# Graph attention: T's low parts from VectorE to GpSimd, V before x on ScalarE, another order in the head

### Which function is being tuned?

```python
# x (128, 128, 512) float32, adj (128, 128, 128) int32; W, Wq, Wk (512, 512)
output = einsum('bni,io->bno', x, W)
q, k   = einsum('bni,io->bno', x, Wq), einsum('bni,io->bno', x, Wk)
alpha  = einsum('bno,bmo->bnm', q, k)
alpha  = softmax(maximum(alpha, 0) * (adj != 0), axis=1)
y      = layernorm(x + einsum('bnm,bmo->bno', alpha, output), axis=-1)   # eps 1e-5
```

### Which lines change?

Both low parts of T of every group are now made on POOL, one semaphore counts them all, and DVE's `split_t` is gone. Per pair, POOL waits for `c_lo_late` (DVE's two splits of q's second half) before it splits x of the odd group, and then goes straight through both parts of x and the first of T; the second of T comes ahead of the third element. ACT copies V of an element before it copies x or T, and spreads the four copies for the even group over four elements (4 to 7) instead of two. In the head w is loaded before x of group 1, ACT interleaves its copies in another order, S's low parts go from DVE to POOL, x of group 1 is split on DVE between the first elements, and x of group 2 on POOL.

```diff
--- before.py
+++ after.py
@@ -171,7 +171,6 @@
         t_sum_done = sem("t_sum_done")
         t_hi_done = sem("t_hi_done")
         t_lo_done = sem("t_lo_done")
-        t_lo_odd = sem("t_lo_odd")
         product_done = sem("product_done")
         p1_copied = sem("p1_copied")
         u2_done = sem("u2_done")
@@ -232,17 +231,13 @@
 
         def wait_x_lo(eng, g, part):
 
-            if g in (1, 2):
-                eng.wait_ge(x_lo_early, 2 * (g - 1) + part + 1)
+            if g == 1:
+                eng.wait_ge(x_lo_early, part + 1)
             else:
-                eng.wait_ge(x_lo_done, 2 * max(g - 2, 0) + part + 1)
+                eng.wait_ge(x_lo_done, 2 * max(g - 1, 0) + part + 1)
 
         def wait_t_lo(eng, g, part):
-
-            if g % 2 and g > 1:
-                eng.wait_ge(t_lo_odd, g - 3 + part + 1)
-            elif g > 0:
-                eng.wait_ge(t_lo_done, (g if g > 1 else 0) + part + 1)
+            reached(eng, t_lo_done, 2 * (g - 1) + part + 1 if g else 0)
 
 
         def block_of(tile, s, h):
@@ -306,8 +301,8 @@
             for c in range(CH):
                 sp.dma_start(wqk_raw[:, c, :], wqkT[c, :, :]).then_inc(wqk_loaded[c], 16)
             load_xT(0)
+            sp.dma_start(w_raw[:, :, :].rearrange("p c n -> p (c n)"), w).then_inc(w_loaded, 16)
             load_xT(1)
-            sp.dma_start(w_raw[:, :, :].rearrange("p c n -> p (c n)"), w).then_inc(w_loaded, 16)
             load_adj(0)
             load_adj(1)
             load_xT(2)
@@ -563,28 +558,36 @@
             for c in range(CH):
                 nc.scalar.activation(moving_hi[:, c, 0:4, :], w_raw[:, c, :].rearrange("p (k n) -> p k n", n=P),
                                      ACT.Copy).then_inc(w_hi_done, 1)
-            for part in range(2):
-                split_x(1, part)
 
             act.wait_ge(m_lo_done, CH)
             nc.scalar.activation(m_sum[:, 0:2, :], q_psum[:, :, 2 * P:4 * P], ACT.Copy).then_inc(m_copied, 1)
             nc.scalar.activation(m_sum[:, 2:4, :], out_psum[:, :, 2 * P:4 * P], ACT.Copy).then_inc(m_copied, 1)
 
+            def split_q0(o):
+                act.wait_ge(q0_summed, o + 1)
+                nc.scalar.activation(moving_hi[:, o, 4:8, :],
+                                     vs_psum[:, o // 2, (o % 2) * N:(o % 2 + 1) * N].rearrange("p (e n) -> p e n", n=P),
+                                     ACT.Copy).then_inc(q0_hi_done, 1)
+
+            def split_s(n):
+                act.wait_ge(s_sum_done, n + 1)
+                nc.scalar.activation(s_hi[:, n, :, :], s_sum[:, n, :, :], ACT.Copy).then_inc(s_hi_done, 1)
+
             for u in range(LAST + 1):
                 here = elements(u)
                 if u == 0:
-                    for o in range(CH):
-                        act.wait_ge(q0_summed, o + 1)
-                        nc.scalar.activation(moving_hi[:, o, 4:8, :],
-                                             vs_psum[:, o // 2, (o % 2) * N:(o % 2 + 1) * N].rearrange("p (e n) -> p e n", n=P),
-                                             ACT.Copy).then_inc(q0_hi_done, 1)
-                        if o == 1:
-                            split_t(1, 0)
-                            split_t(1, 1)
-                        if o == 2:
-                            for n in range(4):
-                                act.wait_ge(s_sum_done, n + 1)
-                                nc.scalar.activation(s_hi[:, n, :, :], s_sum[:, n, :, :], ACT.Copy).then_inc(s_hi_done, 1)
+                    split_q0(0)
+                    split_x(1, 0)
+                    split_x(1, 1)
+                    split_q0(1)
+                    split_t(1, 0)
+                    split_q0(2)
+                    split_t(1, 1)
+                    split_s(0)
+                    split_s(1)
+                    split_q0(3)
+                    split_s(2)
+                    split_s(3)
                 else:
                     before = elements(u - 1)
                     more = u < LAST
@@ -618,19 +621,16 @@
                         normalise(here[e - 4])
                     exponentials(E)
                     split_probs(E)
+                    split_v(E)
                     if u == 0 and e == 1:
                         split_x(2, 0)
                         split_x(2, 1)
-                    if u == 0 and e == 3:
-                        split_t(2, 0)
-                        split_t(2, 1)
-                    if 0 < u < LAST - 1 and e == 4:
-                        split_x(2 * u + 2, 0)
-                        split_x(2 * u + 2, 1)
-                    if 0 < u < LAST - 1 and e == 5:
-                        split_t(2 * u + 2, 0)
-                        split_t(2 * u + 2, 1)
-                    split_v(E)
+                    if u == 0 and e > 1:
+                        split_t(2, e - 2)
+                    if 0 < u < LAST - 1 and 4 <= e < 6:
+                        split_x(2 * u + 2, e - 4)
+                    if 0 < u < LAST - 1 and e >= 6:
+                        split_t(2 * u + 2, e - 6)
             for E in elements(LAST):
                 normalise(E)
 
@@ -676,6 +676,11 @@
                 nc.gpsimd.tensor_tensor(q_out(moving_lo, u, chunk, h), c, f32(q_out(moving_hi, u, chunk, h)),
                                         ALU.subtract).then_inc(c_lo_done, 1)
 
+            def split_s(n):
+                pool.wait_ge(s_hi_done, n + 1)
+                nc.gpsimd.tensor_tensor(s_lo[:, n, :, :], s_sum[:, n, :, :], f32(s_hi[:, n, :, :]),
+                                        ALU.subtract).then_inc(s_lo_done, 1)
+
             def inverse_deviation(E):
                 c = E % COLS
                 pool.wait_ge(var_eps_done, E + 1)
@@ -695,41 +700,50 @@
                     split_t(1, 1)
                     for n in range(4):
                         sum_t(2, n)
-                else:
-                    before = elements(u - 1)
-                    more = u < LAST
-                    g = 2 * u + 1
-                    inverse_deviation(before[-2])
-                    if more:
-                        sum_t(g, 0)
-                    inverse_deviation(before[-1])
-                    if more:
-                        for n in range(1, 4):
-                            sum_t(g, n)
-                    for which in BLOCKS:
-                        split_c(u, 0, which)
-                    split_c(u, 1, 22)
-                    split_c(u, 1, 21)
+                    for n in range(4):
+                        split_s(n)
+                    split_x(2, 0)
+                    split_x(2, 1)
+                    split_t(2, 0)
+                    inverse_deviation(here[0])
+                    split_t(2, 1)
+                    inverse_deviation(here[1])
+                    continue
+                before = elements(u - 1)
+                more = u < LAST
+                g = 2 * u + 1
+                inverse_deviation(before[-2])
+                if more:
+                    sum_t(g, 0)
+                    sum_t(g, 1)
+                inverse_deviation(before[-1])
+                if more:
+                    sum_t(g, 2)
+                    sum_t(g, 3)
+                for which in BLOCKS:
+                    split_c(u, 0, which)
+                split_c(u, 1, 22)
+                split_c(u, 1, 21)
+                if more:
+
+                    pool.wait_ge(c_lo_late, 2 * u)
+                    split_x(g, 0)
+                    split_x(g, 1)
+                    split_t(g, 0)
+                g = 2 * u + 2
                 for e, E in enumerate(here):
-                    if u == 0 and e == 3:
-                        split_t(2, 0)
-                        split_t(2, 1)
-                    if 0 < u < LAST and e < 2:
-                        split_x(2 * u + 1, e)
-                    if 0 < u < LAST - 1:
-                        g = 2 * u + 2
+                    if e == 2 and more:
+                        split_t(g - 1, 1)
+                    if u < LAST - 1:
                         if e == 3:
                             for n in range(3):
                                 sum_t(g, n)
                         if e == 4:
                             sum_t(g, 3)
-                            split_x(g, 0)
-                        if e == 5:
-                            split_x(g, 1)
-                        if e == 6:
-                            split_t(g, 0)
-                        if e == 7:
-                            split_t(g, 1)
+                        if e in (4, 5):
+                            split_x(g, e - 4)
+                        if e in (6, 7):
+                            split_t(g, e - 6)
                     if e >= 2:
                         inverse_deviation(here[e - 2])
             for E in elements(LAST)[-2:]:
@@ -745,12 +759,6 @@
                 dve.wait_ge(x_hi_done, 2 * g + part + 1)
                 nc.vector.tensor_tensor(x_lo[:, g % 3, 2 * part:2 * part + 2, :, :], raw_of(g)[:, 2 * part:2 * part + 2, :, :],
```

(24 more changed lines are left out.)

### What does the profiler show before the change?

One profiled execution on the slowest core, in us unless ns is written; L12 is line 12 of the kernel. 1 busy time (PEld: TensorE's weight loads), 2 busy tenths in 40 slices (PEclk: granted clock), 3 DMA queues, 4 the chain that ended last, 5 costly groups with the idle time before them and its releaser, 6 DMA issues.

```text
span 946.6 us, 13869 instructions
## 1 busy us (share of the span) xinstructions
PE 879.5 (93%) x4898; PEld 787.9 (83%) x4898; DVE 735.9 (78%) x1626; ACT 495.7 (52%) x948; POOL 585.2 (62%) x445
## 2 busy tenths in 40 slices
PE   9698999989899898999989899898999989899896
PEld 6587988888798887988888798887988888798896
DVE  4887777787777887777787777887777787777875
ACT  5354655546455464654646455464654646455353
POOL 4546785756767575784757757575785756757230
PEclk9799999999999999999999999999999999999998
DMA  7232432615325262432615325162342615326041
GB/s 302 65 106 74 126 120 94 196 45 177 113 68 178 65 200 71 126 119 83 207 45 167 111 69 189 59 199 77 109 136 87 202 45 172 111 65 188 17 151 45
DMA packets 46870, 113.11 MB, mean 119 GB/s; under 512 B 5200, under 2 KB 5200, under 8 KB 42576
## 3 DMA queue, kind: packets, MB, share of 16 engines
q1 hardware_dynamic: 46800, 112.22, 36.4%
HBM read 78.64 MB, written 33.55 MB: 119 GB/s over the span
## 4 chain that ended last, share of the span: by engine, by line
PE 78%; DVE 13%; issue 5%; ACT 3%; DMA 0%; POOL 0%; ACTq 0%
PE vs_psum L444 21%; PE vs_psum L435 18%; PE vs_psum L460 15%; PE q_psum L435 13%; PE out_psum L470 10%; DVE moving_lo L795 4%; DVE v_lo L825 1%; DVE t_lo L752 1%; DVE tmp L758 1%; ACT v_hi L534 1%; ACT moving_hi L528 1%; DVE alpha L802 1%; DVE x_lo L746 1%; DVE moving_lo L863 1%; DVE probs_lo L820 1%
## 5 line engine op out<-in xcount | busy, mean ns | idle before, releaser
L682 POOL TENSOR_TENSOR rstd<-var_eps,minus_half 128x1 f32<-128x1 f32 x128 | 71.8, 561 | 295.5 <-DVE var_eps L845 295.5
L551 ACT ACTIVATE x_rows<-x_rows,shift,rstd 128x512 f32<-128x512 f32 x128 | 102.6, 814 | 147.6 <-DVE shift L850 147.6
L641 POOL TENSOR_TENSOR x_lo<-xT_raw,x_hi 128x1024 fp32r<-128x1024 f32 x60 | 157.0, 2628 | 35.4 <-ACT x_hi L507 35.4
L444 PE MATMUL vs_psum<-moving_hi,x_hi 128*128 128x384 f32 x512 | 172.1, 336 | 1.5 <-DVE moving_lo L870 1.5
L444 PE MATMUL vs_psum<-moving_hi,x_lo 128*128 128x384 f32 x512 | 171.7, 335 | 0.0
L444 PE MATMUL vs_psum<-moving_lo,x_hi 128*128 128x384 f32 x512 | 171.6, 335 | 0.0
L460 PE MATMUL vs_psum<-moving_hi,x_hi 128*128 128x256 f32 x512 | 146.6, 286 | 23.0 <-DVE moving_lo L795 15.2
L460 PE MATMUL vs_psum<-moving_hi,x_lo 128*128 128x256 f32 x512 | 145.5, 284 | 0.0
L460 PE MATMUL vs_psum<-moving_lo,x_hi 128*128 128x256 f32 x512 | 145.3, 284 | 0.0
L676 POOL TENSOR_TENSOR moving_lo<-tmp,moving_hi 128x512 fp32r<-128x512 f32 (+1 forms) x96 | 118.8, 1259 | 19.8 <-ACT moving_hi L528 19.8
L825 DVE TENSOR_TENSOR v_lo<-vs_psum,v_hi 128x512 fp32r<-128x512 f32 x128 | 86.8, 678 | 56.3 <-ACT v_hi L534 54.0
(11 more groups left out here) (118 smaller groups left out, 2108.0 us busy)
## 6 DMA issues: line engine op xcount, KB each, us to landing
xT_raw<-xT SPq DMA_DIRECT2D x32, 1024.0 KB, 5.2
x_rows<-rows SPq DMA_DIRECT2D x128, 256.0 KB, 3.8
y_rows<-x_rows SPq DMA_DIRECT2D x128, 256.0 KB, 2.9
adj<-adjT SPq DMA_DIRECT2D x32, 256.0 KB, 4.4
wqk_raw<-wqkT SPq DMA_DIRECT2D x4, 512.0 KB, 5.1
w_raw<-w SPq DMA_DIRECT2D x1, 1024.0 KB, 12.0
```

The costliest lines, as they stand in the source:

```text
L444: mm = nc.tensor.matmul(vs_psum[:, E % 2, V0:V0 + LEFT], data[:, slot, i, E % PACK, :], mov[:, i, 0:3, :], start=(n == 0), stop=(n == 3 * ...
L551: nc.scalar.activation(x_rows[:, E % RING, :], x_rows[:, E % RING, :], ACT.Identity, bias=shift[:, c:c + 1], scale=rstd[:, c:c + 1]).then_ ...
L641: nc.gpsimd.tensor_tensor(x_lo[:, g % 3, 2 * part:2 * part + 2, :, :], xT_raw[:, 2 * part:2 * part + 2, :, :], f32(x_hi[:, g % 3, 2 * part ...
```

### How long did it take before?

| | |
|---|---|
| time, median of 3 runs | 949.42 us (946.75 to 954.53) |
| the profiled execution's own time, and its span | 948.4 us, 946.6 us |
| granted TensorE clock, mean | 0.991 |
| PE busy | 879.5 us (93%) |
| DVE busy | 735.9 us (78%) |
| POOL busy | 585.2 us (62%) |
| ACT busy | 495.7 us (52%) |
| chain that ended last, by engine | PE 78%, DVE 13%, issue 5%, ACT 3%, POOL 0% |
| PE's waits before L470 put down to "issue" | 6.6 us in 16 waits |

### What did the forecast say?

TensorE was taken to set the time, busy 880 us of 947. Savings of 2.4 and 0.3 us per pair less a 0.7 us charge gave 2.0 us x 15 = 30 us; with 5 us in the head, 35 us: 914 us, range 898 to 931.

### What happened to the run time?

Change in run time: -6.5%.

The changed kernel takes 888.29 us (median of 4 runs, 886.61 to 888.66) against 949.18 us for the kernel before (median of 4, 946.75 to 954.53); the ratio is 0.9348, with a 95% interval of 0.9306 to 0.9389. The forecast was 914 us, with a range of 898 to 931. The profiled execution spans 886.8 us against 946.6 us.

The account below looks back on a forecast made before the run.

Parts of the forecast that it names:

- the head: Before the first score matmul: 4.48 us of x_lo and the s_lo splits leave DVE, POOL's longer queue takes some back; 5 us gained.
- the start of a pair: Where q products end and elements begin: ending the DVE and POOL hold-up saves 2.4 us per pair, 36 us in all.
- ScalarE's order: V ahead of x on ScalarE takes most of TensorE's 6.6 us lost before L470: 0.3 us per pair, 4.5 us in all.
- the later T copies: Even group's second T copy moves behind last element's V; t_lo lands about when needed, POOL slips: 0.7 us charged per pair.
- TensorE's two waits: At a pair's start, on probs_lo 1.7 us and DVE's last q split 1.0 us; 0.3 us of the 1.7 kept.
- "issue" waits: TensorE's 6.6 us lost before L470 without a named releaser; V ahead of x should take most, 0.3 us per pair.

### Why the direction was right and the size was not

The main cause of the gain is the mutual hold-up of DVE and POOL at the start of each pair, and it is gone: with POOL's wait taken out and T of the odd group put back on DVE, the changed kernel takes 927.71 us instead of 888.29, so these two account for 39.4 of the 59.1 us that the steps below add up to. Alone they are worth 27.4 us (915.69 us without the wait) and 11.9 us (900.23 us with T on DVE).

The way from before to after, by runs on the chip: 947.36 us; with the new head alone 936.99; with ScalarE's new order of copies as well 927.71; with the wait on POOL and T off DVE 888.29. Step by step that is 10.4, 9.3 and 39.4 us, 59.1 in all. (Beside the changed kernel the kernel before took 949.18 us, 1.8 us more; that is the rest of the 60.9 us.) I had put 5 us for the head, 36 us for the start of a pair, and for ScalarE's order 4.5 us of gain less a charge of 10.5 us for the later T copies: 35 us in all. The misses are 5.4 us on the head, 3.4 us on the start of a pair and 15.3 us on ScalarE's order with its charge, together 24.1. The step that failed is that charge.

- **The start of a pair: right.** I said that DVE and POOL hold each other up, that POOL's wait gives each of DVE's splits of q its 0.6 us, and that of TensorE's two waits (1.7 and 1.0 us) 0.3 us stays: 2.4 us per pair. Measured: the two splits take 1.53 us instead of 3.48 (0.3 us more than my two times 0.6), 0.15 to 0.2 us of wait stays, and 39.4 / 15 = 2.6 us are saved. The wait on POOL carries most of it. T was no load that DVE could not bear: put back with POOL's wait in place, the T split takes 1.21 us and is done before the scores. It costs 0.8 us per pair because it pushes POOL's x splits onto the first probs_lo (2.17 us instead of 1.25).
- **The late T copy on ScalarE and POOL: the step that failed, and the largest miss.** I charged 0.7 us per pair because the even group's second T split, now behind V of the last element, would come about when the product wants it, and because POOL's later work would slip. The place was right and the price was not. In the changed kernel the two T splits end at 371.85 and 375.24 us, and the products that need them start at 372.00 and 375.52 us. The first of these products starts 0.29 us after the matmul before it, and the next matmul 0.30 us after it, where 0.23 us is usual in both places before the change. That makes about 0.13 us in this pair and 0.12 to 0.21 us in the fourteen pairs that have such a split, so by estimate 2 us in place of 10.5. TensorE's only listed wait on T is one of 1.7 us in the head. A queue that slips costs nothing before its slack is used up; here 0.15 and 0.28 us of it were left, and I had charged it without laying the product's start beside the split's end.
- **V ahead of x on ScalarE: mis-sized.** I took it as 0.3 us per pair, most of the 6.6 us that TensorE lost there in 16 waits. Together with the later copies of T it is worth 9.3 us with the old start of a pair, and 21.2 us with the new one: with x and T ahead of V again TensorE stops 30 times for 17.7 us, where the kernel before stopped 16 times for 6.6. The second stop of a pair goes with POOL again. Just ahead of the copies DVE makes `shift`, which reads two inputs from SBUF, while POOL starts on a sum of T. In the kernel before, 13 of the 14 pairs have one stop of 0.35 or 0.36 us, and in them `shift` starts first and takes 0.15 us. In the one pair with two stops (0.49 and 0.80 us) POOL's sum starts first, by 0.09 us, and `shift` takes 1.21 us. In the changed kernel with x and T ahead of V the sum starts first in all fourteen pairs, `shift` takes 1.21 to 1.24 us, and every pair has two stops (0.34 and 0.86 us in all but the first). With V ahead of x `shift` is held up just as long, and TensorE does not stop. That the held-up `shift` makes the second stop is read from the traces, pair by pair; no run moved the sum alone.
- **The head: mis-sized, 5 us against 10.4.** I counted x_lo of group 1 leaving DVE's chain (4.48 us) and let POOL's longer queue take back what s_lo (3.94 us on DVE) gave. TensorE's first scores start at 33.44 instead of 41.04 us, 7.6 us earlier, so most of both is kept. The first product on T comes 9.2 us earlier. Of the other 1.6 us, 2.3 us are clock: before, TensorE had stood idle for 7.8 us, and its granted clock was 0.81 of full speed from 30 to 40 us and 0.68 from 40 to 50, a mix of its two levels of 2.4 and 1.2 GHz; after, it is 1.00 throughout. The 24 matmuls of the first scores take 5.3 us before (41.04 to 46.33) and 3.0 us after (33.44 to 36.40). The rest of the head then takes 15.1 us against 14.4, so 0.7 us is given back; 0.2 us of that is TensorE's wait on POOL's t_lo (1.7 us against 1.5).

The start of POOL's sum and of `shift`: in a pair with one stop and in the pair with two, both before the change, and last in the changed kernel with x and T ahead of V:

```profile
384.34 1.29 POOL L665 TENSOR_TENSOR t_sum<-xT_raw,t_sum 128x512 f32<-128x512 f32 x1
384.23 0.15 DVE L850 SCALAR_TENSOR_TENSOR shift<-mean_var,rstd 128x1 f32<-128x1 f32 x1
...
441.06 1.28 POOL L665 TENSOR_TENSOR t_sum<-xT_raw,t_sum 128x512 f32<-128x512 f32 x1
441.15 1.21 DVE L850 SCALAR_TENSOR_TENSOR shift<-mean_var,rstd 128x1 f32<-128x1 f32 x1
```

```profile
417.31 1.29 POOL L667 TENSOR_TENSOR t_sum<-xT_raw,t_sum 128x512 f32<-128x512 f32 x1
417.37 1.24 DVE L860 SCALAR_TENSOR_TENSOR shift<-mean_var,rstd 128x1 f32<-128x1 f32 x1
```

The T split of the changed kernel that ends at 371.85 us, and the matmuls around the product that needs it:

```profile
369.44 2.41 POOL L670 TENSOR_TENSOR t_lo<-t_sum,t_hi 128x1024 fp32r<-128x1024 f32 x1 [2.89 <-ACT t_hi L510]
...
371.71 0.40 PE L430 MATMUL vs_psum<-x_hi,m_lo 128*128 128x512 f32 x1
372.00 0.47 PE L430 MATMUL vs_psum<-t_hi,s_hi 128*128 128x512 f32 x1
372.30 0.39 PE L430 MATMUL vs_psum<-t_lo,s_hi 128*128 128x512 f32 x1
```

The granted clock and the busy time by stretch, first before, then after (columns: stretch, its length, busy us of PE, PEld, DVE, ACT and POOL, each with its instructions, PE's granted clock, DMA share, GB/s):

```profile
30.00:40.00 10.00, 2.33 (x12) 2.03 (x12) 9.96 (x13) 2.95 (x5) 8.38 (x5) 0.81 0.34 105
40.00:50.00 10.00, 8.96 (x47) 8.82 (x48) 4.02 (x11) 3.95 (x9) 0.00 (x0) 0.68 0.00 0
```

```profile
30.00:40.00 10.00, 8.48 (x55) 7.72 (x55) 7.63 (x12) 4.66 (x12) 9.75 (x8) 1.00 0.00 0
40.00:50.00 10.00, 9.66 (x57) 8.47 (x56) 9.93 (x19) 5.52 (x12) 10.00 (x5) 1.00 0.32 105
```

The listed waits fall short of the time. TensorE's three kinds of wait in the pairs make 46.7 us before (25.7, 15.2 and 5.8 us; the sixteenth of the "issue" waits, 0.76 us, lies in the last unit) and 2.4 us after, where the two "issue" waits left lie outside the pairs. That is 44.3 us less, where fifteen pairs became 50.6 us shorter. How the other 6.3 us divide between gaps too short to be listed, restarts behind a stop and the modelled ends of matmuls was not settled.

The behaviour behind the main cause is one that the Trainium skill states, on the page "SBUF — State Buffer", section "SBUF: two separate sides": VectorE and GpSimd share a pair of ports to SBUF under an exclusive lock, and a VectorE instruction with two SBUF inputs blocks fully while a GpSimd one that reads SBUF holds it. The traces agree: probs_lo, which reads two tiles of SBUF, takes 0.33 us in the changed kernel once POOL is idle (at 402.59 us) and 2.17 us beside POOL's x splits where T of the odd group is back on DVE, while v_lo, which reads PSUM and SBUF, takes 0.69 us beside them.

```profile
402.59 0.33 DVE L828 SCALAR_TENSOR_TENSOR probs_lo<-exps,inv_sum,probs_hi 128x128 fp32r<-128x128 f32 x1
```

### What carries over to other kernels?

Where VectorE and GpSimd both work from SBUF, look at the moment at which both start: a deliberate wait on the engine with slack (here 1.23 us of idle POOL per pair) gave 27.4 us of 888. When several small stops of the limiting engine are to go, don't price each alone in the old trace: a change elsewhere shifts which instructions meet, and the second can be worth more once the first is gone (ScalarE's order: 9.3 us, then 21.2 us). Before charging for work that comes later, lay its end beside the start of what needs it.

### What did the runs show of the hardware that I had not expected?

- The hold-up of a VectorE instruction here followed what was left of POOL's instruction, not its own size. One of 128x1 with two inputs from SBUF (shift) takes 0.15 us beside an idle POOL and 2.09 us beside an x split; it ends at 366.06 us, and POOL's split at 366.04. From the changed kernel, timelines of DVE and of POOL:

```profile
360.12 0.15 DVE L858 SCALAR_TENSOR_TENSOR shift<-mean_var,rstd 128x1 f32<-128x1 f32 x1
...
363.97 2.09 DVE L858 SCALAR_TENSOR_TENSOR shift<-mean_var,rstd 128x1 f32<-128x1 f32 x1
```

```profile
363.65 2.39 POOL L641 TENSOR_TENSOR x_lo<-xT_raw,x_hi 128x1024 fp32r<-128x1024 f32 x1 [0.44 <-ACT x_hi L502]
```

- A VectorE instruction with one input from SBUF was held up too. In the head the conversion of the mask from int32 took 0.41 us before (at 35.43 us) and 2.50 us in the changed kernel, where it ran into POOL's t_lo, which ended at 31.91 us:

```profile
29.68 2.50 DVE L756 TENSOR_SCALAR adj<-adj 128x512 f32<-128x512 int32 x1
```

- One stop of TensorE of 7.8 us in the head was followed by ten microseconds at a mean granted clock of 0.68. In them a matmul of 256 columns of the first scores took 0.41 us, against 0.28 us in the changed kernel. In the pairs, with stops of up to 1.7 us, the mean granted clock was 1.00.
